# Expert rows of a mixture of experts summed into a group's last pair, one scatter-add per pair

**Trace summary.** How to read it: one execution, slowest core, us unless ns; L and a number is a source line. 1 busy time by engine, 2 the same in 40 slices (tenths; PEclk the granted TensorE clock), 3 DMA queues, 4 the chain that set the end, 5 groups by cost and what they waited for, 6 DMA issues and landing times.

```text
span 509.7 us, 13434 instructions
## 1 busy us (share of the span) xinstructions
PE 438.3 (86%) x4704; PEld 300.6 (59%) x4704; DVE 351.8 (69%) x1138; ACT 280.6 (55%) x689; POOL 207.2 (41%) x267
## 2 busy tenths in 40 slices
PE   1666989999999999999999999987547999999970
PEld 0344666776776766767767767654334666666640
DVE  4645467888888788888888887767744666666620
ACT  1255666867867867877778678652212443444430
POOL 3024343442442333334334423421017077877544
PEclk9988899999999999999999999997755999999995
DMA  6425328446335245255164583831514689954423
GB/s 195 145 85 154 121 93 258 127 137 211 106 109 184 98 140 165 89 168 161 68 192 122 166 264 122 279 100 61 169 57 135 194 236 244 281 110 83 61 33 32
DMA packets 76789, 73.31 MB, mean 144 GB/s; under 512 B 6110, under 2 KB 68424, under 8 KB 76744
## 3 DMA queue, kind: packets, MB, share of 16 engines
q1 hardware_dynamic: 70600, 64.22, 39.9%
q0 software_dynamic: 6144, 8.51, 9.3%
HBM read 47.26 MB, written 26.38 MB: 144 GB/s over the span
## 4 chain that ended last, share of the span: by engine, by line
PE 68%; DVE 12%; issue 6%; ACT 5%; DMA 4%; POOL 2%; SPq 1%; POOLq 0%; DVEq 0%; ACTq 0%
PE bank L688 7%; PE bank L428 6%; PE bank L547 6%; PE bank L460 6%; PE bank L473 6%; PE bank L429 6%; PE bank L430 5%; PE bank L663 5%; PE bank L485 3%; PE bank L563 3%; PE bank L676 3%; PE bank L445 2%; PE bank L446 2%; PE bank L464 2%; DMA q_st<-rows_d,slot_tok 2%
## 5 line engine op out<-in xcount | busy, mean ns | idle before, releaser
L870 POOL TENSOR_SCALAR_AFFINE_SELECT a_sq<-a_sq 128x512 f32<-128x512 f32 x128 | 81.2, 644 | 174.9 <-ACT a_sq L712 174.2
L712 ACT ACTIVATE a_sq<-bank 128x384 f32<-128x384 f32 x256 | 107.5, 511 | 15.1 <-PE bank L446 14.7
L688 PE MATMUL bank<-v_w,a_sq 128*128 128x256 f32 x160 | 42.1, 394 | 6.3 <-ACT v_w L814 6.3
L428 PE MATMUL bank<-x_hi,w_hi 128*128 128x256 f16 x128 | 37.4, 292 | 5.2 <-DVE x_lo L986 2.8
L460 PE MATMUL bank<-a_sq,v_w 128*32 128x256 f32 x512 | 41.3, 394 | 0.4 <-POOL a_sq L870 0.4
L429 PE MATMUL bank<-x_hi,w_lo 128*128 128x256 f16 x128 | 37.4, 292 | 0.0
L430 PE MATMUL bank<-x_lo,w_hi 128*128 128x256 f16 x128 | 37.2, 291 | 0.0
L688 PEld LDWEIGHTS bank<-v_w,a_sq 128*128 128x128 f32 x160 | 28.0, 191 | 14.8 <-issue 12.4
L925 POOL DMA_INDIRECT out_x<-v_w,idx_s x16 | 25.1, 1570 | 23.5 <-ACT v_w L824 19.5
L753 ACT CAST x_hi<-bank 128x512 f16<-128x512 f32 x16 | 9.4, 585 | 45.8 <-PE bank L473 45.8
L547 PE MATMUL bank<-wo_s,o_nt 128*128 128x256 f32 x128 | 33.0, 402 | 1.2 <-ACT o_nt L743 1.2
(11 more groups left out here) (196 smaller groups left out, 1278.7 us busy)
## 6 DMA issues: line engine op xcount, KB each, us to landing
k_stack_d<-k_hl SPq DMA_DIRECT2D x32, 256.0 KB, 2.5
q_st<-q_stack_d SPq DMA_DIRECT2D x32, 256.0 KB, 3.3
k_st<-k_stack_d SPq DMA_DIRECT2D x16, 512.0 KB, 4.5
w_gu<-in_wgu SPq DMA_DIRECT2D x16, 384.0 KB, 4.4
rows_d<-row SPq DMA_DIRECT2D x16, 320.0 KB, 3.0
x_all<-in_wgu SPq DMA_DIRECT2D x12, 384.0 KB, 4.1
x_all<-in_x SPq DMA_DIRECT2D x16, 256.0 KB, 4.6
q_stack_d<-q_hl SPq DMA_DIRECT2D x16, 256.0 KB, 2.1
```

The lines of the kernel that those rows point to most:

```text
L428: pe.matmul(o, w[0], xx[0], start=first, stop=False)
L688: mm = pe.matmul(SUM[i], same[q % 2][j][:, 128 * i:128 * i + 128], e_o[k % 4], start=i == j and i % 2 == 0, stop=j == GROUP - 1, skip_grou ...
L712: sq = act.activation(a_sq[:, h % 8, :], S_BANK[h % 4][:, 0:384], ACT.Square)
L870: m = pool.affine_select(out=a, in_=a, pattern=[[0, 2], [0, 2], [1, P]], compare_op=ALU.is_ge, fill=0.0, base=0, channel_multiplier=-1)
```

**Timings so far.**

| | before |
|---|---|
| time, median of 3 runs | 512.12 us (511.15 to 512.17) |
| the profiled execution: time, span | 511.44 us, 509.7 us |
| PE busy | 438.3 us (86%) |
| DVE busy | 351.8 us (69%) |
| ACT busy | 280.6 us (55%) |
| POOL busy | 207.2 us (41%) |
| share of the chain of waits: PE, DVE, ACT, DMA, POOL | 68%, 12%, 5%, 4%, 2% |

**Task.**

```python
x = x + _L0_attn_ref(_layernorm(x, axis=-1), ...)
x = x + _L0_ffn_ref(_layernorm(x, axis=-1), ...)
# E = 64 experts, K = 6 per token, CAP = 64 slots an expert, H = 256, I = 96
scores = jax.nn.softmax(xf @ gate_w.T, axis=-1)
topk_w, topk_idx = jax.lax.top_k(scores, K)
...
buf_tok = jnp.full((E, CAP), T, jnp.int32).at[sorted_e, pos].set(sorted_tok, mode='drop')
buf_w = jnp.zeros((E, CAP), x.dtype).at[sorted_e, pos].set(sorted_w, mode='drop')
gx = xp[buf_tok]
gu = jnp.einsum('ech,ehi->eci', gx, gate_up_proj)
g, u = jnp.split(gu, 2, axis=-1)
hid = jax.nn.silu(g) * u
eo = jnp.einsum('eci,eih->ech', hid, down_proj) * buf_w[..., None]
routed = jnp.zeros((T + 1, h), x.dtype).at[buf_tok.reshape(-1)].add(eo.reshape(-1, h))[:T]
shared = jax.nn.silu(xf @ shared_gate_w.T) * (xf @ shared_up_w.T) @ shared_down_w.T
return (routed + shared).reshape(b, s, h)
```

**Modification.** The rows of a group's tokens are now added into the last pair in which the token stands, and no longer into the first. So a pair's sum is complete once its own rows are there, and it is copied out and scattered pair by pair, and not after the whole group. The output rows are kept as two f16 parts, high (ACT) and low (DVE), and the 0/1 matrices are f16, so each f32 product becomes two f16 products. The comparison on DVE gives its row sum in the same instruction, and covers the group's pairs from its own on. The two gate multiplications over half the partitions become one over all, with a row weight made first. The summing stage follows one iteration later, DVE and ACT run their stages in another order, there are 16 gather buffers, 14 gathers are issued ahead of the first scatter, and then three a group. POOL fills and copies one more constant tile in the attention phase.

```diff
-GX = 12
+GX = 16
+FIRST = 14
...
-C_ROW, C_HALF = 474, 490
-C_N = 498
+C_ROW, C_HALF, C_SIDE, C_LATER = 474, 490, 498, 500
+C_N = 564
...
-    c[:, C_LOW] = -2.0 * NT * (p < 64)
+    c[:, C_LOW] = -2.0 * NT
...
+    for half in range(2):
+        c[:, C_SIDE + half] = p // 64 == half
+    c[:, C_LATER:C_LATER + 64] = p[:, None] < 64
...
-        def cut(tensor, *widths):
+        def cut(tensor, *widths, dt=F32):
...
-            ap = ap.bitcast(F32)
+            ap = ap.bitcast(dt)
...
+        g_x += [piece for t in row for piece in cut(t, ROW, ROW)]
...
         e_th = cut(q_sq, I2, I2)
-        e_o = cut(v_w[0], *4 * [H])
-        o_s = cut(v_w[1], *4 * [H]) + cut(o_t, *4 * [H])
-        same = [cut(a_sq, 1280, 1280)[i] for i in range(2)]
-        same = [[s[:, 64 * j * (j + 1):64 * (j + 1) * (j + 2)] for j in range(GROUP)] for s in same]
+        e_hi = [piece for t in v_w for piece in cut(t, *4 * [H], dt=F16)]
+        e_lo = [piece for t in v_w for piece in cut(t, *8 * [H], dt=F16)[4:]]
+        o_s = cut(o_t, *4 * [H]) + cut(o_n, H, H) + cut(o_nt, H, H)
+        same = [cut(a_sq, 512, 384, 256, 128, 512, 384, 256, 128, dt=F16)[GROUP * i:GROUP * i + GROUP] for i in range(2)]
 
...
-        SUM = [bank[5 + i // 2][:, 256 * (i % 2):256 * (i % 2) + 256] for i in range(GROUP)]
+        SUM = [bank[5 + i][:, 0:H] for i in range(2)]
...
-                need(pe, sem("e_o"), k)
+                need(pe, sem("e_lo"), k)
...
                 q, j = k // GROUP, k % GROUP
                 pe.wait_ge(sem("same"), k + 1)
-                pe.wait_ge(sem("e_o"), k + 1)
+                pe.wait_ge(sem("e_lo"), k + 1)
+                need(pe, sem("sum_read"), k - 1)
                 for i in range(j + 1):
-                    if i == j and i % 2 == 0:
-                        need(pe, sem(f"sum_read{i // 2}"), 2 * q)
-                    mm = pe.matmul(SUM[i], same[q % 2][j][:, 128 * i:128 * i + 128], e_o[k % 4],
-                                   start=i == j and i % 2 == 0, stop=j == GROUP - 1, skip_group_check=True)
+                    pick, slot = same[q % 2][i][:, 128 * (j - i):128 * (j - i) + 128], (k - j + i) % (2 * GROUP)
+                    pe.matmul(SUM[k % 2], pick, e_hi[slot], start=i == 0, stop=False)
+                    mm = pe.matmul(SUM[k % 2], pick, e_lo[slot], start=False, stop=i == j)
                 mm.then_inc(sem("combined"), 1)
 
...
-            expert_steps((tokens, 0), (gather_t, 0), (combine, 4), (hidden_t, 2), (gate_up, 1), (down, 3))
+            expert_steps((tokens, 0), (gather_t, 0), (combine, 5), (hidden_t, 2), (gate_up, 1), (down, 3))
...
+            def output_high(k):
                 act.wait_ge(sem("e_down"), k + 1)
-                need(act, sem("combined"), k - 3)
-                act.copy(e_o[k % 4], EO).then_inc(sem("e_o"), 1)
+                need(act, sem("combined"), GROUP * (k // GROUP - 1))
+                act.copy(e_hi[k % (2 * GROUP)], EO).then_inc(sem("e_hi"), 1)
 
             def sum_copy(k):
-
-                if k % GROUP < GROUP - 1:
-                    return
-                q = k // GROUP
                 act.wait_ge(sem("combined"), k + 1)
-                need(act, sem("added"), 16 * GROUP * (q - 1))
-                for i in range(2):
-                    act.copy(o_s[GROUP * (q % 2) + i], SUM[i]).then_inc(sem("sum_read0"), 1)
-
-            expert_steps((gathered_copy, 0), (hidden_copy, 2), (sum_copy, 4), (gate_tanh, 1), (output_copy, 3))
+                need(act, sem("added"), 16 * GROUP * (k // GROUP - 1))
+                act.copy(o_s[k % (2 * GROUP)], SUM[k % 2]).then_inc(sem("sum_read"), 1)
+
+            expert_steps((output_high, 4), (gathered_copy, 0), (sum_copy, 5), (hidden_copy, 2), (gate_tanh, 1))
 
...
+            pool.memset(later[:], 1.0).then_inc(sem("setup"), 1)
+            pool.wait_ge(sem("setup"), 9)
...
+                pool.tensor_copy(later[:, 0:64], cst[:, C_LATER:C_LATER + 64]).then_inc(sem("later"), 1)
+                pool.wait_ge(sem("later"), 1)
...
+                pool.wait_ge(sem("sum_read"), k + 1)
                 need(pool, sem("added"), 16 * GROUP * (k // GROUP))
                 pool.indirect_dma_start(out=out_rows, out_offset=bass.IndirectOffsetOnAxis(ap=idx_s[:, k:k + 1], axis=0),
                                         in_=o_s[k % (2 * GROUP)], in_offset=None, compute_op=ALU.add,
                                         bounds_check=NT - 1, oob_is_err=False).then_inc(sem("added"), 16)
 
-            for k in range(GX):
+            for k in range(FIRST):
                 gather(k)
             for q in range(PAIRS // GROUP):
                 for k in range(GROUP * q, GROUP * q + GROUP):
                     scatter(k)
-                for k in range(GROUP * q + GX, min(GROUP * q + GX + GROUP, PAIRS)):
+                for k in range(FIRST + 3 * q, min(FIRST + 3 * q + 3, PAIRS)):
...
             dve.wait_ge(sem("value3"), NB)
             chain(dve.tensor_scalar(slot_m[:], slot_f[:], cst[:, C_LOW:C_LOW + 1], None, ALU.add))
 
+            dve.wait_ge(sem("later"), 1)
+
             def equal_slots(k):
-
 
                 q, j = k // GROUP, k % GROUP
                 dve.wait_ge(sem("tokens"), q + 1)
-                need(dve, sem("combined"), k - 2 * GROUP + 1)
-                eq = same[q % 2][j]
-                dve.tensor_scalar(eq, TOK[:, 0:128 * j + 128], slot_f[:, k:k + 1], None, ALU.is_equal).then_inc(sem("same"), 1)
+                need(dve, sem("combined"), GROUP * (q - 1))
+                dve.scalar_tensor_tensor(same[q % 2][j], TOK[:, 128 * j:512], slot_f[:, k:k + 1], later[:, 0:512 - 128 * j],
+                                         ALU.is_equal, ALU.mult, accum_out=seen[:, k:k + 1]).then_inc(sem("same"), 1)
                 dve.wait_ge(sem("same"), k + 1)
-                chain(dve.tensor_reduce(seen[:, k:k + 1], eq[:, 0:128 * j + 64], AX, ALU.add))
                 dve.scalar_tensor_tensor(idx_s[:, k:k + 1], seen[:, k:k + 1], float(2 * NT), slot_m[:, k:k + 1],
                                          ALU.mult, ALU.add).then_inc(sem("idx_s"), 1)
 
             def hidden(k):
+                dve.wait_ge(sem(f"gathered{k % FLIGHT}"), 16 * (k // FLIGHT + 1))
+                chain(dve.scalar_tensor_tensor(side[:], g_x[k % GX][:, H + 2 * k:H + 2 * k + 2], 1.0, cst[:, C_SIDE:C_SIDE + 2],
+                                               ALU.mult, ALU.mult, accum_out=w_row[:, k:k + 1]))
                 dve.wait_ge(sem("e_th"), k + 1)
                 gu = GU[k % 2]
                 dve.scalar_tensor_tensor(e_t1[k % 2], e_th[k % 2], 1.0, gu[:, 0:I2], ALU.add, ALU.mult).then_inc(sem("e_t1"), 1)
                 dve.wait_ge(sem("e_t1"), k + 1)
                 need(dve, sem("htr"), k - 1)
-                dve.wait_ge(sem(f"gathered{k % FLIGHT}"), 16 * (k // FLIGHT + 1))
-                for e in range(2):
-
-                    r = slice(64 * e, 64 * e + 64)
-                    w = g_x[k % GX][r, H + 2 * k + e:H + 2 * k + e + 1]
-                    eh = dve.scalar_tensor_tensor(e_h[k % 2][r, :], e_t1[k % 2][r, :], w, gu[r, I2:2 * I2], ALU.mult, ALU.mult)
-                eh.then_inc(sem("e_h"), 1)
-
-            def sum_copy(k):
-
-                if k % GROUP < GROUP - 1:
-                    return
-                q = k // GROUP
-                dve.wait_ge(sem("combined"), k + 1)
-                need(dve, sem("added"), 16 * GROUP * (q - 1))
-                for i in range(2, GROUP):
-                    dve.tensor_copy(o_s[GROUP * (q % 2) + i], SUM[i]).then_inc(sem("sum_read1"), 1)
-
-            expert_steps((equal_slots, 0), (sum_copy, 4), (hidden, 1))
+                dve.scalar_tensor_tensor(e_h[k % 2], e_t1[k % 2], w_row[:, k:k + 1], gu[:, I2:2 * I2],
+                                         ALU.mult, ALU.mult).then_inc(sem("e_h"), 1)
+
+            def output_low(k):
+                dve.wait_ge(sem("e_hi"), k + 1)
+                dve.tensor_tensor(e_lo[k % (2 * GROUP)], EO, e_hi[k % (2 * GROUP)], ALU.subtract).then_inc(sem("e_lo"), 1)
```

More of the change, by code:

```diff
@@ L240, in block_kernel @@
         seen = sb("seen", [P, PAIRS])
+        later = sb("later", [P, 512], F16)
+        side = sb("side", [P, 2])
+        w_row = sb("w_row", [P, PAIRS])
         idx_s = sb("idx_s", [P, PAIRS], U32)
@@ L633, in _ @@
             pe.wait_ge(sem("s_ready"), 1)
-            pe.wait_ge(sem("setup"), 10)
+            pe.wait_ge(sem("setup"), 11)
             pipeline(pe, body, 2)
@@ L809, in hidden_copy @@
                 act.copy(e_ht[k % 2], HTR).then_inc(sem("e_ht"), 1)
-            def output_copy(k):
+            def output_high(k):
                 act.wait_ge(sem("e_down"), k + 1)
-                need(act, sem("combined"), k - 3)
-                act.copy(e_o[k % 4], EO).then_inc(sem("e_o"), 1)
+                need(act, sem("combined"), GROUP * (k // GROUP - 1))
+                act.copy(e_hi[k % (2 * GROUP)], EO).then_inc(sem("e_hi"), 1)
             def sum_copy(k):
-                if k % GROUP < GROUP - 1:
```

(35 more changed lines are left out.)

**Effect.** Run time went down by 0.82%.

| | before | after |
|---|---|---|
| time, median | 512.14 us (511.15 to 512.40, 4 runs) | 507.32 us (506.13 to 509.63, 4 runs) |
| the profiled execution: time, span | 511.44, 509.7 us | 509.63, 507.7 us |
| PE busy | 438.3 us | 423.4 us |
| DVE busy | 351.8 us | 333.5 us |
| ACT busy | 280.6 us | 285.0 us |

The ratio is 0.9918, with a 95% interval of 0.9891 to 0.9946: the change takes 4.8 us off, where 18 us were forecast. PE lost 15 us of work, and the span only 2 us in the profiled execution, which was the slowest of the four runs.

A forecast was written before the change was run, and what follows sets the result against it. POOL was taken to bound the expert phase at 11.2 us a group: first sum near 398.5 us, six groups to 466, last scatter near 485, then 5.5 us. The span ends near 492, the time is 494 us, range 487 to 503.

The forecast's parts named there:

- the first scatter near 398.5 us: Start of the expert phase: 14 gathers from 379.8 end at 397.7 us, and the first pair's sum is ready near 398.5.
- PE alone at about 10 us a group: Expert phase: without the wait for the output copy as well, PE alone would need about 10 us per four pairs.
- A product of the sums: PE's sums in the expert phase: 20 f16 products a group at 0.11 us, 2.2 us, against 4.9 us before.
- Six groups with gathers then end near 466 us: POOL in the expert phase: four scatters and three gathers take 11.2 us a group, six groups ending near 466 us.
- PE follows the last gathers: End of the expert phase: PE comes behind POOL's last gathers and makes the last sum near 481 us.
- its strongest way to the other side: Expert phase: late gathers stall PE several us a group, the longer DVE chain eats the rest; 515 us, chance of slower 0.03.
- the tail: After the six groups: each scatter follows its pair, the last starts near 485 us, 5.5 us remain, span ends near 492.

**Why the prediction was half right, and what it missed.**

The change gained 4.8 us (512.14 to 507.32), and 18 us were forecast, to 494 in a range of 487 to 503. The direction was right, the time lay outside the range.

**Main cause of the small gain.** The new gather order, 14 ahead and then three a group, lets PE run out of gathered rows: PE uses four pairs in 11.07 us when no gather is late, while POOL issues only three gathers in each group of four scatters, and such a group took 11.4 to 16.3 us. From 440 us on PE waits for late gathers, 11.6 us in four waits, and near the end POOL waits for sums that PE may make only after such a gather: the longest stop of PE ran from 474.4 to 479.2 us. With 16 gathers ahead and nothing else changed the kernel took 502.71 us, a ratio to before of 0.9793 instead of 0.9918 (the 95% intervals do not meet); with 14 ahead and four gathers a group it was 0.9804, and there the trace has the whole gain behind the first 17 scatters, where PE had waited for late gathers. So the gather order alone costs about 6 us of the 13 that were missing: 0.0125 x 512 = 6.4. With the gather order of before, 12 ahead and then four a group, the ratio was 0.9853, whose interval overlaps that of the change and so decides nothing.

**Right in the main: what the change gives.** The forecast had the first scatter near 398.5 us instead of 408.1, and it was 400.26. It had PE alone at about 10 us a group, and it was 11.07; 0.90 us of that is a wait for the comparison on DVE, which had not been counted. A product of the sums was put at 0.11 us, and that is what it takes at full clock. With each product of the sums made twice, which brings their cost near that of before, the kernel took 1.0115 of before. By this the cheaper sums are worth about 10 us, and without them the change would have been no gain.

**Wrong: "Six groups with gathers then end near 466 us".** This is the step that failed. The forecast reckoned that from scatter 0 to scatter 24, counted from 0, six groups of four scatters and three gathers take 11.2 us each, POOL's instructions with no wait between them, 67 us in all. Measured were 481.62 - 400.26 = 81.4 us. The timeline gives the idle time beyond the usual 0.30 us ahead of an instruction:

| wait of POOL | us |
|---|---|
| scatters 1 to 3, for the first sums of PE (0.40 + 0.75 + 2.13) | 3.3 |
| scatters 4, 8, 12, for the landing of the group before (1.68 + 1.65 + 2.01) | 5.3 |
| scatters 19, 23, 24, for sums that stood behind a late gather (0.96 + 1.91 + 1.57) | 4.4 |

Together 13.0 of the 14 us. The first row is mostly PE's pace: it needs 2.15 us and more for a pair even at full clock (465.87 to 468.02 us), and POOL 1.85 for a scatter. The landing wait was left out, although the kernel before has its 16 DMA engines fully busy at 435 to 448 us (share 1.00): its scatters take 5.3 us in the median of 396 to 422 us from issue to landing, 5.1 in 422 to 461 us, and 3.7 in the quiet stretch from there on. Four gathers, 5.1 us, had nearly covered that; three, 3.8 us, do not. Without the loads of the late weights these waits went and the first groups were 11.39 us apart, and the kernel took 0.9853 of before, some 3 us less than the change, with intervals that overlap slightly. The Trainium skill, page "DMA: Bandwidth & Descriptors", section "Anatomy of one DMA — SWDGE (gpsimd) path", puts the fixed cost of a transfer issued by GpSimd at about 2 us, most of it the time until the write is confirmed. The trace is in keeping with it: in the quiet stretch 3.7 - 1.57 of POOL's own work leave 2.1 us, which it does not divide further.

**Wrong: "PE follows the last gathers".** It does, but POOL follows PE as well. The forecast let each engine run at its own pace and took the slower. With both orders fixed, the sum of pair k is made in iteration k + 5 behind the transpose of pair k + 5, and the gathers stand behind the scatters, so the waits of the two add up. The forecast had named this danger, three gathers a group arriving late and stalling PE in each group, as its strongest way to the other side, 515 us. It happened, but only from 440 us on, four stops of 2.2 to 4.8 us. How sharp it is, one run shows: with the scatters held back until their group was complete the kernel took 539.50 us, a ratio of 1.0499, with late groups 21.4 to 21.8 us apart, each engine standing while the other worked.

**A wait can be paid again in the clock.** After the 4.8 us wait that ends at 479.21 a product takes 0.21 us, and not 0.11, until about 484.5. Here are that stretch and one at full clock (us; busy time of PE, its weight loads, DVE, ACT and POOL with their instructions; then granted clock, DMA share, GB/s):

```profile
479.20:484.50 5.30, 5.29 (x26) 3.12 (x26) 1.68 (x8) 2.02 (x7) 2.17 (x2) 0.50 0.36 75
465.80:470.00 4.20, 4.13 (x38) 3.12 (x40) 1.54 (x8) 2.42 (x8) 3.59 (x3) 1.00 0.49 102
```

The granted clock was 0.50, so PE was at the lower of its two levels, 1.2 and not 2.4 GHz. By these rows 5.3 us of work at half the clock cost an estimated 2.6 us. The three scatters behind scatter 24 were each late again for their sums, by 3.2 us in all, in part for this and in part because PE's pace for a pair is slower than POOL's for a scatter. Not each wait had this price: behind the one of 2.17 us that ends at 465.87 the clock stayed at 1.00. The Trainium skill, page "TensorE: Matmul & The Clock Gate", section "HAM oscillation — how this bites in real kernels", describes it: a wait for data lets the clock fall, and the next piece of work starts slowly. The trace agrees for the wait of 4.8 us, with 0.50 behind it.

**Right: the tail.** From scatter 24 to 31 the forecast had 19 us, and it was 500.62 - 481.62 = 19.0. That it fits so closely is in part luck, as the 3.2 us of waits above were no term of it. The scatter pair by pair seems to have saved little at the end, for the last group's first scatter waits for the landing of the group before (495.05), and the four of it then go out back to back. From the end of the last scatter to the end of the span it was 5.5 us, as before.

**Left open.** Even with 16 gathers ahead the kernel stays some 7 us above the forecast. The rest of the landing waits and of the wait for gather 31 are seen in its trace, but were not taken away together: 16 gathers ahead with four a group was not run. What the scatter pair by pair is worth by itself is not shown either, since holding the scatters back changed the loop as well. Nor are the single gate multiplication and the new order of the engines' stages tested apart.

**What to carry to other kernels.**

Where one in-order queue both feeds an engine and drains it, add up the loop and not the two rates: for each drain, name the last feed that must have landed before it can go, and see how many places ahead of it that feed stands. Fewer feeds a round than the consumer uses is a loan on the lead. Count the rounds until it is spent, and put as many feeds ahead as fit into the time in which the queue has nothing to drain; here two more cost nothing and gave 6 us.

**What the runs showed of the hardware.**

The expert phase began at 379.9 to 382.9 us in the profiled executions of the changed kernel and its variants, whose work up to there is the same: a spread of 3 us in one execution each, about as wide as several of the effects in question. A kernel's median over several runs is to be compared, and in single traces a stretch from its own start.

A scatter with add of 128 rows of 256 f32 takes POOL 1.55 to 1.63 us, a gather of 128 rows of 320 f32 0.94 to 1.21 us, in the expert phase of all eight kernels, beside the weight loads and without them. The landing does change with the other traffic: in the kernel before the median of a scatter was 5.3 us at 396 to 422 us, beside the loads, and 3.7 us from 461 us on.
